# Attention scores contracted over one head's 32 partitions instead of over 128 with zero-padded keys

## What was changed

Each score matmul reads the 32 partitions of one head on both sides, from a key tile that is stored once, and so occupies a quarter of the array's rows. A bank is filled by one head: 12 fills a unit in place of 11, in both passes, with the tiles (1), (2 and 0), (3) of the max pass and (1 and 3), (2), (0) of the exp pass. The columns that go through the array are as many as before. The masked copies, their mask, the clearing of the buffer and the 28 key DMAs go; the hidden layers' buffer that shared their space gets its own. The probabilities are laid out by head, the order of the products with V becomes 3, 1, 2, 0, and the lags and the steps of the side work are scaled to 12.

```diff
-MAX_BANKS = [(qt, tuple(range(h, h + n))) for qt, n in ((0, 4), (1, 2), (2, 1), (3, 1)) for h in range(0, PER, n)]
-EXP_BANKS = [(kt, tuple(range(h, h + n))) for kt, n in ((3, 4), (2, 2), (1, 1), (0, 1)) for h in range(0, PER, n)]
-STEPS = len(MAX_BANKS)
+MAX_FILLS = [(head, tiles) for tiles in ((1,), (2, 0), (3,)) for head in range(PER)]
+EXP_FILLS = [(head, tiles) for tiles in ((1, 3), (2,), (0,)) for head in range(PER)]
+STEPS = len(MAX_FILLS)
+PV_ORDER = (3, 1, 2, 0)
...
-EXP_LAG = 15
-M_LAG = 13
-PV_LAGS = (23, 3), (23, 2), (25, 1), (29, 0)
-ROWS_LAG, TURN_LAG, NORM_LAG = 30, 31, 31
+EXP_LAG = 16
+M_LAG = 14
+PV_LAGS = (23, 3), (23, 1), (27, 2), (31, 0)
+ROWS_LAG, TURN_LAG, NORM_LAG = 32, 33, 33
...
-        kT_flat = sb("kT_flat", [P, TOKENS], F32R)
-        alone_all = sb("alone_all", [P, KRING * PER * TOKENS], F32R)
-        head_mask = sb("head_mask", [P, PER])
+        kT = sb("kT", [P, KRING, TOKENS], F32R)
+        hidden_all = sb("hidden_all", [P, 3 * KT * TOKENS], F32R)
...
-            sp.wait_ge(alone_cleared, 1)
-            for u in range(1, UNITS):
...
-                for head in range(PER):
-                    r = slice(ROWS * head, ROWS * (head + 1))
-                    sp.dma_start(kT[r, u % KRING, head, :].bitcast(F32),
-                                 kT_flat[r, :].bitcast(F32)).then_inc(alone_in[u % KRING], 16)
...
-            nc.gpsimd.memset(alone_all[:, PER * TOKENS:].bitcast(F32), 0.0).then_inc(alone_cleared, 1)
...
-                nc.tensor.matmul(banks[:, BANK_S + n % SRING, 0:len(heads) * nk], qT_max[:, u % 2, qt * P:nk],
-                                 kT[:, u % KRING, heads[0]:heads[-1] + 1, 0:nk], start=True, stop=True).then_inc(s_full, 1)
+                for head, qt, at, nk in max_parts(fill):
+                    r = slice(ROWS * head, ROWS * (head + 1))
+                    last = nc.tensor.matmul(banks[:, BANK_S + n % SRING, at:at + nk], qT_max[r, u % 2, qt * P:nk],
+                                            kT[r, u % KRING, 0:nk], start=True, stop=True)
+                last.then_inc(s_full, 1)
...
-                for i, head in enumerate(heads):
-                    last = nc.tensor.matmul(banks[:, BANK_E + n % ERING, i * nq:(i + 1) * nq],
-                                            kT[:, u % KRING, head, kt * P:(kt + 1) * P],
-                                            qT_exp[:, u % 2, kt * P:TOKENS], start=True, stop=True)
+                r, at = slice(ROWS * head, ROWS * (head + 1)), 0
+                for kt in tiles:
+                    nq = TOKENS - kt * P
+                    last = nc.tensor.matmul(banks[:, BANK_E + n % ERING, at:at + nq],
+                                            kT[r, u % KRING, kt * P:(kt + 1) * P],
+                                            qT_exp[r, u % 2, kt * P:TOKENS], start=True, stop=True)
+                    at += nq
                 last.then_inc(e_full, 1)
...
-            for head in range(PER // 2, PER):
-                last = nc.scalar.activation(kT[:, 0, head, :], banks[:, F_BANKS[f_bank("copy0")]], ACT.Copy,
-                                            scale=head_mask[:, head:head + 1])
...
-                for head in range(PER // 2):
-                    last = nc.vector.tensor_scalar(kT[:, 0, head, :], banks[:, F_BANKS[f_bank("k0")]],
-                                                   head_mask[:, head:head + 1], None, ALU.mult)
-                last.then_inc(f_empty[f_bank("k0")], 1)
+                nc.vector.tensor_copy(kT[:, 0, :], banks[:, F_BANKS[f_bank("k0")]]).then_inc(f_empty[f_bank("k0")], 1)
```

More of the change, by code:

```diff
@@ L45 @@
 UNITS = BATCHES * GROUPS
-MAX_BANKS = [(qt, tuple(range(h, h + n))) for qt, n in ((0, 4), (1, 2), (2, 1), (3, 1)) for h in range(0, PER, n)]
-EXP_BANKS = [(kt, tuple(range(h, h + n))) for kt, n in ((3, 4), (2, 2), (1, 1), (0, 1)) for h in range(0, PER, n)]
-STEPS = len(MAX_BANKS)
+MAX_FILLS = [(head, tiles) for tiles in ((1,), (2, 0), (3,)) for head in range(PER)]
+EXP_FILLS = [(head, tiles) for tiles in ((1, 3), (2,), (0,)) for head in range(PER)]
+STEPS = len(MAX_FILLS)
+PV_ORDER = (3, 1, 2, 0)
+PROB_AT = {1: 0, 3: 3 * P, 2: 4 * P, 0: 6 * P}
+PROB_COLS = 10 * P
 MAX_END = STEPS * UNITS
-EXP_LAG = 15
-M_LAG = 13
-PV_LAGS = (23, 3), (23, 2), (25, 1), (29, 0)
-ROWS_LAG, TURN_LAG, NORM_LAG = 30, 31, 31
+EXP_LAG = 16
+M_LAG = 14
+PV_LAGS = (23, 3), (23, 1), (27, 2), (31, 0)
+ROWS_LAG, TURN_LAG, NORM_LAG = 32, 33, 33
 END = MAX_END + EXP_LAG
@@ L66 @@
 MAIN_STEPS = MAX_END + 3
[L69 to L72, removed]
+ON0_STEP, PROJ0_STEP, Y0_STEPS, XT0_STEP = 71, 76, (79, 80, 81), 104
+GATE_STEPS = (106, 108, 110, 111)
+SCALES_STEP = 38
+FLAG_STEP = 87
 HIGH_STEPS = (1, 2, 3, 5)
-LOW_STEPS = (35, 39, 43, 47, 54, 58)
-LOW_SUMS = (8, 10, 46, 50, 54, 60, 76, 78)
+LOW_STEPS = (38, 42, 47, 51, 59, 63)
+LOW_SUMS = (8, 10, 50, 54, 59, 65, 83, 85)
 LAST_K_STEP, LAST_Q_STEP = 0, 2
@@ L84 @@
 GATE_BANKS = ((BANK_F, BANK_S + 2), (BANK_S, BANK_S + 1))
-HIDDEN_BANKS = (BANK_E + 1, BANK_E + 2, BANK_E)
+HIDDEN_BANKS = (BANK_E, BANK_E + 1, BANK_E + 2)
 OUT_BANKS = (((BANK_O, 0, TILES),), ((BANK_S, 0, TILES // 2), (BANK_S + 1, TILES // 2, TILES)))
@@ L107, in side_work @@
 def side_work():
-    at = {-1: ["xn0"] + [f"qkv0{t}" for t in range(TILES)] + ["q0", "k0", "copy0"]}
+    at = {-1: ["xn0"] + [f"qkv0{t}" for t in range(TILES)] + ["q0", "k0"]}
     def put(step, name):
@@ L193, in build @@
         krows_c = krows_all[:].rearrange("p (t c) -> p t c", t=TILES)
-        kT = alone_all[:].rearrange("p (r a n) -> p r a n", r=KRING, a=PER)
         qT_max = qT_all[:].rearrange("p (r n) -> p r n", r=2)
         v_sb = sb("v_sb", [P, BATCHES, TILES, GROUPS, V_COLS])
-        probs = sb("probs", [P, TILES, PER, TOKENS])
+        probs = sb("probs", [P, PER, PROB_COLS])
         rowmax = sb("rowmax", [P, BATCHES, TILES, HEADS])
@@ L232, in build @@
         h0_hi, h0_lo = hidden(qrows_all, 0), hidden(qrows_all, 1)
-        h1_lo, h1_hi = hidden(alone_all, 0), hidden(alone_all, 1)
-        h2_hi, h2_lo = hidden(krows_all, 0), hidden(alone_all, 2)
+        h1_lo, h1_hi = hidden(hidden_all, 0), hidden(hidden_all, 1)
+        h2_hi, h2_lo = hidden(krows_all, 0), hidden(hidden_all, 2)
         xt_hi, xt_lo = qT_all[:, 0:TOKENS], qT_all[:, TOKENS:2 * TOKENS]
@@ L240, in build @@
         ffn_in = sem("ffn_in")
-        alone_in = [sem(f"alone_in{r}") for r in range(KRING)]
-        alone_cleared = sem("alone_cleared")
         w_in = [sem(f"w_in{n}") for n in range(W_PIECES)]
@@ L247, in build @@
         v_cleared = sem("v_cleared")
-        mask_cleared = sem("mask_cleared")
         half_made = sem("half_made")
@@ L313, in at_lag, with last_fill, max_parts @@
             return u if rest == 0 and 0 <= u < UNITS else None
+        def last_fill(kt):
+            return max(n for n, (_, tiles) in enumerate(EXP_FILLS) if kt in tiles)
         def exps_of(u, kt):
-            return STEPS * u + max(n for n, (k, _) in enumerate(EXP_BANKS) if k == kt) + 1
-        def alone_count(u):
-            return 16 * PER * (u // KRING + (u % KRING > 0))
+            return STEPS * u + last_fill(kt) + 1
+        def max_parts(n):
+            head, tiles = MAX_FILLS[n]
+            at = 0
+            for qt in tiles:
+                yield head, qt, at, (qt + 1) * P
+                at += (qt + 1) * P
         block = ctx.enter_context(nc.Block())
@@ L441, in _ @@
             for s in range(END):
-                for kt in range(TILES):
-                    last_bank = max(n for n, (k, _) in enumerate(EXP_BANKS) if k == kt)
-                    u = at_lag(s, EXP_LAG + last_bank)
+                for kt in PV_ORDER:
+                    u = at_lag(s, EXP_LAG + last_fill(kt))
                     if u is not None:
                         pool.wait_ge(exp_done, exps_of(u, kt))
-                        diag = probs[:, kt, :, 0:P]
+                        diag = probs[:, :, PROB_AT[kt]:PROB_AT[kt] + P]
                         nc.gpsimd.affine_select(out=diag, in_=diag, compare_op=ALU.is_ge, fill=0.0, base=0,
@@ L525, in side @@
                                      start=True, stop=True).then_inc(f_full[b], 1)
-                elif kind in ("q", "k", "copy"):
+                elif kind in ("q", "k"):
                     u = int(arg)
@@ L565, in side, with max_scores, exp_scores @@
                                      stop=True).then_inc(f_full[b], 1)
[L567 to L571, removed]
+            def max_scores(u, fill):
+                n = STEPS * u + fill
+                if fill == 0:
                     pe.wait_ge(f_empty[f_bank(f"q{u}")], f_uses(f"q{u}"))
[L574 to L578, removed]
+                    pe.wait_ge(f_empty[f_bank(f"k{u}")], f_uses(f"k{u}"))
                 if n >= SRING:
                     pe.wait_ge(s_reduced, n - SRING + 1)
-                nk = (qt + 1) * P
-                nc.tensor.matmul(banks[:, BANK_S + n % SRING, 0:len(heads) * nk], qT_max[:, u % 2, qt * P:nk],
```

(54 more changed lines are left out.)

## What the kernel has to compute

```python
x = L0_attn_x                                   # 16 x 512 x 128, f32
x = x + layernorm(attn(layernorm(x)))           # 16 heads of 8, rope, causal
x = x + layernorm(ffn(layernorm(x)))            # gated silu, then two gelu layers of 512

# attn, for each batch and head
scores = einsum('bhid,bhjd->bhij', q, k) * HD ** -0.5
scores = where(causal, -inf, scores)
out = einsum('bhij,bhjd->bhid', softmax(scores), v)
return merge_heads(out) @ proj_w.T + proj_b
```

## The kernel as it stood

| | |
|---|---|
| time, median of 3 (lowest to highest) | 190.68 us (190.08 to 190.76) |
| span of the profiled execution, slowest core | 190.3 us |
| spans of all cores | 185.5 to 190.3 us |
| TensorE busy | 156.7 us, 82% |
| VectorE busy | 139.6 us, 73% |
| ScalarE busy | 115.1 us, 60% |
| GpSimd busy | 89.9 us, 47% |
| chain that ended last | TensorE 46%, VectorE 31%, issue 9%, ScalarE 6% |

### One profiled run, no edit

The page is one execution under the profiler, slowest core; times in us unless marked ns, Lnnn a source line. Parts: engine busy times, 40 slices in busy tenths (PEclk is TensorE's granted clock), DMA queues, the critical chain, the costliest instruction groups (busy, mean ns, idle before and its releaser), DMA issues.

```text
span 190.3 us, 2866 instructions; the slowest of 8 cores (185.5 to 190.3 us)
## 1 busy us (share of the span) xinstructions
PE 156.7 (82%) x902; PEld 108.3 (57%) x902; DVE 139.6 (73%) x469; ACT 115.1 (60%) x227; POOL 89.9 (47%) x120
## 2 busy tenths in 40 slices
PE   4529948889998997989999893799999749999960
PEld 4515826568654664646674551465577537778850
DVE  3583689998989989797867886028848771946874
ACT  4215175956897786978678583258555631885740
POOL 7455990767954272747134942124757640020202
PEclk9955885975999999999999999579999966999997
DMA  4994000210020200102020000000000000000011
GB/s 120 256 332 135 0 2 0 59 43 16 1 54 3 52 5 17 41 0 55 3 55 3 3 0 3 3 0 3 0 0 0 0 0 0 3 0 2 0 55 55
DMA packets 4944, 6.57 MB, mean 35 GB/s; under 512 B 832, under 2 KB 3520, under 8 KB 4928
## 3 DMA queue, kind: packets, MB, share of 16 engines
q1 hardware_dynamic: 4496, 5.91, 11.0%
q10 hardware_dynamic: 432, 0.46, 0.9%
HBM read 4.01 MB, written 0.52 MB: 24 GB/s over the span
## 4 chain that ended last, share of the span: by engine, by line
PE 46%; DVE 31%; issue 9%; ACT 6%; POOL 3%; DMA 2%; POOLq 1%; DVEq 0%; ACTq 0%
PE banks L582 9%; DVE banks L1119 8%; PE banks L598 8%; PE banks L617 7%; DVE xn L1048 6%; PE banks L646 5%; PE banks L647 5%; PE banks L524 4%; PE banks L504 3%; PE banks L502 3%; DMA x_sb<-x 2%; POOL rstd L373 2%; DVE x_sb L1230 2%; DVE qrows_all L1129 2%; PE banks L496 2%
## 5 line engine op out<-in xcount | busy, mean ns | idle before, releaser
L1119 DVE CUSTOM_DVE_ANT_0 banks<-banks,later 128x128 f32<-128x128 f32 (+3 forms) x128 | 59.5, 515 | 8.4 <-PE banks L582 8.3
L818 ACT ACTIVATE probs<-banks 128x512 f32<-128x512 f32 (+1 forms) x88 | 46.4, 561 | 15.4 <-PE banks L598 15.2
L582 PE MATMUL banks<-alone_all,qT_all 128*128 128x512 f32 (+1 forms) x88 | 41.1, 478 | 5.0 <-DVE rowmax L1119 2.4
L598 PE MATMUL banks<-qT_exp,alone_all 128*128 128x128 f32 (+3 forms) x128 | 36.6, 350 | 4.3 <-issue 4.3
L449 POOL TENSOR_SCALAR_AFFINE_SELECT probs<-probs 128x512 f32<-128x512 f32 x32 | 20.3, 637 | 41.5 <-ACT probs L818 41.5
L582 PEld LDWEIGHTS banks<-alone_all,qT_all 128*128 128x128 f32 x88 | 18.0, 207 | 22.6 <-DVE rowmax L1119 14.3
L598 PEld LDWEIGHTS banks<-qT_exp,alone_all 128*128 128x128 f32 x128 | 24.8, 213 | 7.9 <-issue 7.1
L617 PE MATMUL banks<-probs,v_sb 128*32 128x128 f32 (+3 forms) x256 | 23.1, 456 | 0.4 <-DVE o_tok L1147 0.4
L373 POOL TENSOR_TENSOR rstd<-veps,neg_half 128x4 f32<-128x4 f32 x8 | 8.1, 1013 | 25.4 <-DVE veps L1041 25.4
L1119 DVE DVE_READ_ACCUMULATOR2_ANT rowmax<- 128x1 f32 x128 | 17.7, 138 | 0.0
L647 PE MATMUL banks<-alone_all,w_hi 128*128 128x512 f32 (+1 forms) x48 | 17.4, 376 | 0.0
(11 more groups left out here) (128 smaller groups left out, 290.5 us busy)
## 6 DMA issues: line engine op xcount, KB each, us to landing
ffn_f<-ffn_w SPq DMA_DIRECT2D x4, 704.0 KB, 12.0
alone_all<-kT_flat SPq DMA_DIRECT2D x28, 64.0 KB, 2.0
x_sb<-x SPq DMA_DIRECT2D x2, 256.0 KB, 6.4
out<-x_sb SPq DMA_DIRECT2D x4, 128.0 KB, 1.9
wqkv<-qkv_w ACTq DMA_DIRECT2D x1, 192.0 KB, 4.6
qkvb<-qkv_b ACTq DMA_DIRECT2D x1, 192.0 KB, 7.6
ropes<-rope ACTq DMA_DIRECT2D x1, 64.0 KB, 10.0
wproj<-proj_w SPq DMA_DIRECT2D x1, 64.0 KB, 11.2
```

Of the source, the lines that this page charges most:

```text
L582: nc.tensor.matmul(banks[:, BANK_S + n % SRING, 0:len(heads) * nk], qT_max[:, u % 2, qt * P:nk], kT[:, u % KRING, heads[0]:heads[-1] + 1, ...
L598: last = nc.tensor.matmul(banks[:, BANK_E + n % ERING, i * nq:(i + 1) * nq], kT[:, u % KRING, head, kt * P:(kt + 1) * P], qT_exp[:, u % 2, ...
L818: nc.scalar.activation(probs[:, kt, heads[0]:heads[-1] + 1, 0:nq], banks[:, BANK_E + n % ERING, 0:len(heads) * nq].rearrange("p (h n) -> p ...
L1119: last = nc.vector.tensor_tensor_reduce(score, score, later[:, (TILES - 1 - qt) * P:], 1.0, MASKED, ALU.add, ALU.max, rowmax[:, b, qt, hea ...
```

## Expected

The prediction took VectorE's work to bound the loop, with only its 8.3 us wait for score banks removable. 190.7 - 3 (wait) - 2.3 (clearing) - 0.7 (first keys' copy) = 184.7 us; predicted 185, between 180 and 195.

## On the chip

Slower: a run takes 23.7% more time than it did.

The changed kernel took 235.92 us (median of 4, 234.91 to 236.66) against 190.57 us before: ratio 1.237, 95% interval 1.2305 to 1.2434. The spans of the profiled execution lie between 226.9 and 234.3 us.

A forecast was written before the change was run, and what follows sets the result against it.

The forecast's parts named there:

- TensorE and VectorE are both close to full in the loop: Attention loop: TensorE and VectorE each busy 8.95 of 10 us at the full clock, ScalarE 7.99.
- Quarters of the rows overlap, so TensorE is less loaded, the ring stays fuller, and 3 us of VectorE's wait go: Loop: overlapping score matmuls keep the three score banks fuller, saving 3 of VectorE's 8.3 us wait for them.
- More changes of the array's shape keep part of the gain: Loop: extra shape changes, with ScalarE's instructions and load, keep the rest of the 8.3 us wait; no separate size given.
- The new list costs nothing but four instructions a unit on ScalarE: Loop: four more ScalarE instructions a unit, named among what keeps the rest of the 8.3 us wait; no separate price.
- The key DMAs were off the path: Key transfers: the DMAs that go were taken to be off the path; no gain counted for them.
- The start gains 3 us: Start: 2.3 us from dropping GpSimd's clearing of the key buffer (up to 3.1), 0.7 from the first keys' single copy.
- The strongest way to the other side: quarters of the rows do not hold the full clock, about 204 us: Loop: at half clock products with V cost 23.1 us more; about 204 us; slower by over 0.5% had chance 0.23.
- the scores gain nothing: Loop, within the slower case: at half the clock the score matmuls, 41.1 and 36.6 us of TensorE, gain nothing.

## Afterwards

### Why the prediction was wrong

I had forecast 185 us, between 180 and 195; the kernel took 235.9. Main cause: the score matmuls in a quarter of the array's rows keep TensorE at 1.2 GHz through the attention loop, on a path where TensorE was already nearly full. The granted clock there is 0.50 where it was 0.94; the loop took 124.3 us in place of 85.3. With the same list of instructions and all 128 rows in the score matmuls the clock was 0.90 and the kernel took 206.7 us, not 235.9. The 45.4 us that were lost divide thus, by kernels each of which differs from the one above it in what its step names:

| kernel | us | clock in the loop | step |
|---|---|---|---|
| before | 190.6 | 0.94 | |
| change, score matmuls over all 128 rows | 206.7 | 0.90 | +16: the whole new list, 12 fills of one head each, no copied keys |
| the same, and the change's shape changes around transposes | 217.5 | 0.88 | +11: shape changes |
| change | 235.9 | 0.50 | +18: a quarter of the rows |

The last two steps are good to some 2 us each. The last is net: it holds the half clock and the overlap of quarters, which pays some back.

Point by point:

- *TensorE and VectorE are both close to full in the loop.* Right, and the reason why a slower TensorE went straight into the time: VectorE's wait for score banks went from 8.3 to 38.3 us.
- *Quarters of the rows overlap, so TensorE is less loaded, the ring stays fuller, and 3 us of VectorE's wait go.* This is the step that failed. The overlap is real: with all heads forced into one quarter the kernel took 256.6 us, 20.7 more. The load that it takes away was priced at an unchanged clock, and that clock fell to half: 0.50 in the loop. The products with V, from which I read the overlap, had run at a clock of 0.94 among matmuls that fill the array's rows; among those in quarters they took 38.7 us in place of 23.1.
- *More changes of the array's shape keep part of the gain.* Right in kind, and never priced. A change of shape costs 0.15 to 0.17 us at the full clock; as many as the new kernel adds, put into the kernel with all 128 rows, cost about 11 us, more than the whole gain in the forecast. The Trainium skill, in "TensorEngine Tiling (Array Packing)", Key Properties, says that changing the tiling mode drains TensorE. The traces agree that it costs time, at these prices.
- *The new list costs nothing but four instructions a unit on ScalarE.* Wrong by 16 us, though every score matmul was in full rows. ScalarE's instructions were not the cost, and I had miscounted them: one exp more a unit, 233 instructions in all in place of 227, with the exps at 46.5 us as before (46.4). Without the copies that DMAs made, the keys' transposes stand behind the queries' in one bank and overwrite a tile that the exp pass still reads; the in-order lists of TensorE and ScalarE wait on each other in each unit (idle time before ScalarE's key copies 6.1 us with all 128 rows, 1.6 in the kernel before). With four key tiles and the transposes one step earlier, and all 128 rows, the kernel took 196.7 us in place of 206.7, and that idle time was 0.5 us. "The key DMAs were off the path" was true of the transfers; the separate copy kept the two lists apart. Where the other 6.6 us lie stays open.
- *The start gains 3 us.* Right. Without the clearing, the four normalizing instructions took 1.11 us in place of 4.18, and though TensorE then waited 2.28 us for the rope table, the slowest core's first score matmul came 3.4 us earlier (23.25 us in place of 26.69). Its first row maximum came 2.1 us earlier: VectorE normalizes the second batch ahead of it, which began 2.7 us earlier but took 4.13 us in place of 3.56. On the eight cores it came at 21.6 to 27.1 us, before at 28.3 to 29.2: most gained more.
- *The strongest way to the other side: quarters of the rows do not hold the full clock, about 204 us.* This is what happened; I had given slower a chance of 0.23, and the price was 32 us too low. It priced the products with V alone (+23.1 forecast, +15.6 measured). That the scores gain nothing was right: 41.1 and 36.6 us of TensorE before, 40.8 and 37.3 after. It left out the shape changes, the list, and what follows the last row maximum, where the exp scores of the eighth unit ran at 0.50 too (+7.1 us on the slowest core).

That few rows, rather than something that goes with them, keep the clock down rests on three runs. With one quarter for all heads nothing overlapped and it stayed at 0.50, without a shape change for 4.5 us and more at a time; with as many shape changes but full rows it was 0.88; with half of the rows it was 0.56. No run had quarters without any shape change, so that quarters alone would do it is not shown. It is not the busy time: TensorE's records cover 91% of the loop after and 92% before. The Trainium skill, in "TensorE: Matmul & The Clock Gate", Part 1, ties the clock to how busy TensorE has been; by the busy time in these records that does not tell the two kernels apart. What the chip counts in a quarter-row matmul was not measured, and a dense row of shape changes took the clock too, with nine tenths of the score columns in full rows (0.72 in the loop).

### What to carry to other kernels

Zero rows in an operand are not only waste: here the padded keys kept all rows of the array in use and the clock mostly at 2.4 GHz (0.94 in the loop), and dropping them halved it for every matmul of the slowest core's loop, those with V and the transposes too. Before tiling the rows, count the shape changes that it puts between the new matmuls and the others, price them from a trace, and run the same list once with full rows, though its scores are then sums over heads: that one run separates the array's share from the list's. And a copy that looks like overhead may be what lets two in-order lists run apart.

### What the runs showed of the hardware

- A change of the array's shape between neighbouring matmuls cost 0.15 to 0.17 us at 2.4 GHz, and 0.24 us at 1.2 GHz where each fill held two; 128 full-row matmuls put between quarter-row ones cost 0.82 us each, three times the 0.27 us of their columns, lost overlap included.
- Matmuls in different quarters of the rows overlap also when they write different banks at full width: three times 512 columns in 0.64 us at 1.2 GHz.
- A clock of 0.50 stood for some 140 us on a TensorE that the records show 95% busy, when all scores used one quarter of the rows.
- Rows that hold zeros kept the clock as rows with data did: 0.94 in the loop with zero-padded keys, 0.90 with all 128 rows of data.
